# An attention, feed-forward and expert kernel on 8 cores: float32 weight loads with on-chip casts, and a reordered expert stage

## What was changed

**Start.** Weights come as float32 in blocks of 256 columns through Sync's queue into a ring of five buffers FS, in the order of `WJOBS`, and are cast by VectorE (`vcast`), ScalarE (`scast`) and GpSimd (`gcast`); a load waits for the cast of the block five before it. The first eight x tiles come as float32 as well. The semaphore of the first wait, `d_c0`, counts three constants; `bdm` and `maskc` count on `d_c1`, the other four are issued behind all weights. Slots 0 to 2 make no V products; slot 3 makes all eight, last, into two banks by turns. `xsq(4)` stands earlier. The Wo and controller loads move from the start to slot 4.

**Experts.** The rounds follow `RND`, so that tiles 0 to 15 aren't read in the last two. SE has its slot index outside. The f2 blocks are loaded from 40 finished f1 pairs on, in parts, into freed space; the tiles of YR that they overwrite are loaded again later (`ylload`). `f1pair(7, ...)` and `f2blk(0, ...)` alternate. `pmd` is laid out so that PX is one transfer with 4 KB per partition. MG and PX[0] are loaded during the rounds, memsets and the first two BD are made during rounds 6 and 7. There are four output buffers of their own, and ScalarE's order in the pairs is another.

```diff
+RND = ((0, 0), (0, 1), (1, 1), (1, 0), (2, 0), (3, 0), (2, 1), (3, 1))
+    WJOBS = tuple((m, b) for b in range(4) for m in ("G", "Q", "K")) + tuple(("V", b) for b in range(4))
+    VCASTS = (("Q", 0), ("Q", 1), ("Q", 2), ("Q", 3), ("V", 2), ("V", 3))
+    SCASTS = (("G", 0),)
+    GCASTS = (("K", 0), ("G", 1), ("K", 1), ("G", 2), ("K", 2), ("G", 3), ("K", 3), ("V", 0), ("V", 1))
 # tensor_A
-        e.wait_ge(S["d_const"], 16 * NCONST)
+        e.wait_ge(S["d_c0"], 16 * 3)
...
+            if s == 3:
+                for i in range(8):
+                    if i == 0:
+                        e.wait_ge(S["s_q"], 2 * s + 2)
+                    elif i == 1:
+                        e.wait_ge(S["s_k"], 2 * s + 2)
+                    else:
+                        e.wait_ge(S["s_v"], i - 1)
+                    vproj((P1, P0)[i % 2], i // 4, i % 4)
 # tensor_C
-        for pr in range(8):
-            f1pair(7, pr)
         for b in range(8):
+            if b < 4:
+                f1pair(7, 2 * b)
+                f1pair(7, 2 * b + 1)
             f2blk(0, b)
 # vector_A, in slot s behind state()
+            if s < 3:
+                vcast("Q", s + 1)
 # gpsimd_A, in slot s ahead of the multiplies
+            if s < 3:
+                gcast("G", s + 1)
+                if s == 0:
+                    rinv(4)
+                gcast("K", s + 1)
+            if s == 3:
+                gcast("V", 0)
+                gcast("V", 1)
+            if s == 4:
+                allcast(e)
 # sync_prog
+        def wfload(j):
+            m, b = WJOBS[j]
+            if j >= 5:
+                e.wait_ge(*wcast(*WJOBS[j - 5]))
+            e.dma_start(out=FS[j % 5][:, :, :], in_=dW["W" + m.lower()].rearrange("(k p) c -> p k c", p=128)
+                        [:, :, b * 256:(b + 1) * 256]).then_inc(S["d_fs%d" % (j % 5)], 16)
...
+        def pxload(p):
+            e.dma_start(out=PX[p % 3].rearrange("p b t -> p (b t)"),
+                        in_=pmd[:, p, :, :].rearrange("e b t -> e () (b t)").broadcast_to([8, 16, 2048])
+                        ).then_inc(S["d_px%d" % (p % 3)], 16)
 # scalar_C
                     ibev(p + 1, 2 * i, 0)
-                    ibev(p + 1, 2 * i + 1, 0)
                     ibev(p + 1, 2 * i, 1)
                 if i == 2:
                     onorm(2 * p)
-            onorm(2 * p + 1)
+                if p > 0 and i == 0:
+                    onorm(2 * p - 1)
+                if p + 1 < NPR:
+                    ibev(p + 1, 2 * i + 1, 0)
```

More of the change, by code:

```diff
@@ L117, in build_nc @@
     XN = [sbt("XN%d" % i, [128, D], BF16) for i in range(2)]
+    sf = contextlib.ExitStack()
+    sbt = sb_in(sf)
+    FS = [sbt("FS%d" % i, [128, NKC, 256], F32) for i in range(5)]
+    XF3 = sbt("XF3", [128, D], F32)
+    sf.close()
+    sbt = sb_in(sa)
     QT = [QT0, sbt("QT1", [128, NHP, TW], BF16)]
@@ L180, in build_nc @@
     sbt = sb_in(sc2)
-    SE = [sbt("SE0", [128, NKC, 16, 128], BF16), SE1]
+    SE = [sbt("SE0", [128, 16, NKC, 128], BF16), SE1]
     sc2.close()
     sbt = sb_in(sc)
-    F2 = [F20] + [sbt("F2%d" % i, [128, 8, D], BF16) for i in (1, 2)]
+    F23 = sbt("F23", [128, 8, D], BF16)
+    IB = [sbt("IB%d" % i, [128, D], BF16)[:, :] for i in range(8)]
     sc.close()
@@ L311, in fproj, with vproj @@
                 i.then_inc(S[done], 1)
-            def vproj(bank, half):
-                if s == 0:
-                    e.wait_ge(S["d_wv1" if half else "d_wv"], 16)
+            def vproj(bank, half, j=j):
+                if s == 3 and j == 0:
+                    e.wait_ge(*wcast("V", 2 * half))
+                    e.wait_ge(*wcast("V", 2 * half + 1))
                 for kc in range(NKC):
@@ L786, in vector_A @@
         hevict(3)
+        vcast("Q", 0)
         for s in range(NSLOT):
@@ L1228, in scalar_A @@
                 lnu(2 * s + 1)
+                if s == 0:
+                    xsq(4)
                 qcopy(2 * s)
@@ L1258, in scalar_A @@
                 ocopy(1)
+            if s >= 4 and pj:
+                vcopy(1)
             if pj:
-                vcopy(1)
                 expqk(2 * s + 1)
+            if s == 3:
+                for i in range(8):
+                    vcopy(i // 4, i % 4)
             if s + 5 < NS:
@@ L1317, in ibev @@
                 e.wait_ge(S["p_sct"], 4 * ((k - IBR) // 8 + 1))
-            e.copy(IB[k % IBR][:, half * 512:(half + 1) * 512], PK[2 * (k % 3) + half][:, :]
+            if k == 0:
+                e.wait_ge(S["p_f1"], 56)
+            if k == 12 and half == 0:
+                e.wait_ge(S["p_f1"], 64)
+            e.copy(IB[k % IBR][:, half * 512:(half + 1) * 512], PK[ibbank(k) + half][:, :]
                    ).then_inc(S["s_ib"], 1)
@@ L1684, in sync_prog @@
-        pxload(0)
-        e.wait_ge(S["g_P"], 100)
-        e.dma_start(out=MG, in_=dC["maskg"]).then_inc(S["d_rx"], 16)
+        for i in range(6):
+            e.wait_ge(S["p_f1"], 40 + 2 * i)
+            if i == 0:
+                e.wait_ge(S["g_P"], 96)
+                e.dma_start(out=MG, in_=dC["maskg"]).then_inc(S["d_rx"], 16)
+                e.wait_ge(S["p_sel"], 96)
+            if i < 4:
+                f2load(YR[:, 8 + 2 * i:10 + 2 * i, :], 1, 2 * i, 2 * i + 2, 1)
+            else:
+                f2load(YR[:, 2 * i - 4:2 * i - 2, :], 2, 2 * i - 8, 2 * i - 6, 2)
```

334 lines of the change are left out of this document (206 added, 128 removed).

## The computation

```python
def rms(x, g): return x * rsqrt(mean(x * x) + 1e-6) * g
def gla(h):                                   # 16 heads of 64
    q, k = l2norm(h @ Wq), l2norm(h @ Wk)
    v, a = h @ Wv, sigmoid(h @ Wg)
    S_t = a_t[..., None] * S_{t-1} + k_t[..., None] * v_t[..., None, :]
    o_t = einsum('bhkv,bhk->bhv', S_t, q_t)
    return o @ Wo
x2 = x + gla(rms(x, g_attn))
h = rms(x2, g_ffn)
y1 = layernorm(x + x2 + (silu(h @ w1) * (h @ w2)) @ w3)
logits = einsum('...btd,des->...btes', groups_of_16(y1), controller) + tie
perm = (logits == max over the 16 tokens of a group)
sel = einsum('...btd,...btes->...besd', grouped, perm)
inner = relu(einsum('...besd,desf->...besf', sel, f1) + bias)
inter = einsum('...besf,esfd->...besd', inner, f2)
out = layernorm(y1 + einsum('...besd,...btes->...btd', inter, perm))
```

## Where the time went without the edit

| | |
|---|---|
| Runs shown | 2129.44 and 2387.77 us, median of the two 2258.6 us |
| Profiled execution | 2127.49 us; span of its slowest core (core 1) 2125.9 us |
| Spans of the 8 cores | 2104.7 to 2125.9 us; granted clock 0.986 to 0.990 |
| Busy share of core 1 | TensorE 93%, VectorE 53%, ScalarE 39%, GpSimd 26% |
| Chain that ended last | TensorE 74%, DMA 7%, VectorE 6%, issue 6% |

### Profiler output for the unedited kernel

How to read it: one execution, slowest core, us unless ns; L and a number is a source line. 1 busy time by engine, 2 the same in 40 slices (tenths; PEclk the granted TensorE clock), 3 DMA queues, 4 the chain that set the end, 5 groups by cost and what they waited for, 6 DMA issues and landing times.

```text
span 2125.9 us, 43701 instructions; the slowest of 8 cores (2104.7 to 2125.9 us)
## 1 busy us (share of the span) xinstructions
PE 1978.3 (93%) x14624; PEld 963.0 (45%) x14624; DVE 1129.0 (53%) x2023; ACT 835.4 (39%) x1518; POOL 556.5 (26%) x755
## 2 busy tenths in 40 slices
PE   1889999999999989999999999999999998958987
PEld 0344444444444444444444444444444446842332
DVE  1567777777777885333323333333424226745666
ACT  1676666666666541202011111202020105835665
POOL 3334444344334340200000010000000013425554
PEclk9999999999999999999999999999999999978999
DMA  8914676745511344660707052010100044254664
GB/s 91 151 22 66 89 97 90 90 71 87 96 41 41 76 156 127 165 110 12 109 26 106 30 67 74 12 50 12 50 12 30 12 149 161 82 134 92 120 123 132
DMA packets 108950, 173.41 MB, mean 82 GB/s; under 512 B 19504, under 2 KB 61104, under 8 KB 106896
## 3 DMA queue, kind: packets, MB, share of 16 engines
q0 software_dynamic: 53200, 84.94, 27.0%
q1 hardware_dynamic: 55536, 85.68, 14.3%
HBM read 189.10 MB, written 75.86 MB: 125 GB/s over the span
## 4 chain that ended last, share of the span: by engine, by line
PE 74%; DMA 7%; DVE 6%; issue 6%; ACT 3%; SPq 2%; POOL 1%; DVEq 0%; ACTq 0%; POOLq 0%
PE PK L603 14%; PE PK L528 13%; PE PK L534 13%; PE PK L309 11%; PE PK L317 5%; PE PK L327 4%; PE PK L662 3%; DMA F<-pmd 2%; DMA fbias<-fb 2%; PE PK L646 1%; SPq L1680 1%; PE PK L717 1%; DVE BF L811 1%; DMA permtm<-c_maskg 1%; DVE AM L843 1%
## 5 line engine op out<-in xcount | busy, mean ns | idle before, releaser
L1282 ACT ACTIVATE SL<-PK 128x512 bf16<-128x512 f32 (+1 forms) x176 | 105.1, 597 | 766.5 <-PE PK L528 740.5
L961 DVE TENSOR_TENSOR UB<-SL,PK 128x512 bf16<-128x512 bf16 x168 | 115.5, 688 | 403.6 <-PE PK L534 398.5
L528 PE MATMUL PK<-H,W 128*128 128x512 bf16 x1344 | 319.4, 381 | 2.1 <-ACT SL L1282 1.7
L534 PE MATMUL PK<-H,W 128*128 128x512 bf16 x1344 | 317.5, 379 | 0.0
L603 PE MATMUL PK<-W,UB 128*128 128x512 bf16 x1408 | 306.5, 379 | 0.0
L603 PEld LDWEIGHTS PK<-W,UB 128*128 128x128 bf16 x1408 | 137.4, 98 | 164.0
L534 PEld LDWEIGHTS PK<-H,W 128*128 128x128 bf16 x1344 | 131.6, 98 | 158.9 <-issue 0.5
L528 PEld LDWEIGHTS PK<-H,W 128*128 128x128 bf16 x1344 | 128.2, 98 | 149.8 <-issue 6.9
L1437 POOL TENSOR_TENSOR QT<-QR,EQ 128x512 bf16<-128x512 bf16 x64 | 74.8, 1168 | 420.4 <-ACT EQ L1209 420.4
L309 PE MATMUL PK<-HT,WQ 128*128 128x512 bf16 x512 | 121.2, 379 | 2.5 <-ACT KR L1179 2.3
L317 PE MATMUL PK<-WV,HT 128*128 128x512 bf16 x512 | 123.2, 384 | 0.3 <-ACT QR L1173 0.2
(11 more groups left out here) (162 smaller groups left out, 3118.0 us busy)
## 6 DMA issues: line engine op xcount, KB each, us to landing
w12d<-w POOLq DMA_DIRECT2D x10, 1024.0 KB, 15.5
W<-w12d POOLq DMA_DIRECT2D x5, 2048.0 KB, 11.9
y<-OU SPq DMA_DIRECT2D x18, 512.0 KB, 10.1
x2d<-permreg SPq DMA_DIRECT2D x32, 256.0 KB, 2.0
xsd<-permreg SPq DMA_DIRECT2D x32, 256.0 KB, 2.5
XSL<-xsd SPq DMA_DIRECT2D x32, 256.0 KB, 2.8
f1d<-f POOLq DMA_DIRECT2D x4, 2048.0 KB, 23.8
f2d<-f POOLq DMA_DIRECT2D x4, 2048.0 KB, 40.8
```

What stands on the lines that cost most here:

```text
L528: i = e.matmul(PK[b1][0:rows, :], W12[:, wslice(0, kc, mc)], H2[t % 2][:, kc, :], start=(kc == 0), stop=(kc == NKC - 1))
L534: i = e.matmul(PK[b2][0:rows, :], W12[:, wslice(1, kc, mc)], H2[t % 2][:, kc, :], start=(kc == 0), stop=(kc == NKC - 1))
L961: e.tensor_tensor(UB[:, mc, :], SL[k % 2][:, :], PK[b2][:, :], ALU.mult).then_inc(S["v_u"], 1)
L1282: e.activation(SL[k % 2][0:rows, :], PK[w12bank(t, mc)[0]][0:rows, :], AF.Silu).then_inc(S["s_silu"], 1)
```

## Expected

Waits for small transfers queued behind others, at the start and before the first scatter, were taken as the winnable time; gains of 25 (start), 22 (transition) and 19 (pairs) make 66 off 2127.5, so 2061 us, range 2046 to 2090.

## Timing with the edit

Run time went down by 2.7%.

The changed kernel takes 2071.05 us (median of 9 runs) where the kernel before took 2128.46 (median of 8 on the same chip): a ratio of 0.973, 95% interval 0.971 to 0.9751, so 57 us faster. Two of the eight executions before and one of the nine after ran with far less granted clock on one die; they are in the medians, and the ratio leaves them out. The profiled execution took 2068.05 us, its 8 cores 2058.5 to 2066.5 us.

The account below looks back on a forecast made before the run.

Parts of the forecast that it names:

- the signs that I had named: Checks from start to last scatter: first product 22 to 28 us, slot 4 from 103 to 108, pairs 180 to 188.
- First product: Start of slot 0: smaller gate constants bring TensorE's first product from 51.67 to 24.5 us, a gain of 27.
- The loads: Float32 weight loads at the start: 3.6 us per 1 MB block, hidden behind ScalarE; upper bound 6 us a block.
- both load rivals: Start: float32 loads pace it at 6 us a block, 2078, chance 0.17; Sync's queue slow, 2151, chance 0.05.
- a sign of being wrong: Slots 1 to 3: a cast that waits for its block would show the forecast wrong, as would a block over 5 us.
- Slots 0 to 3: First four slots with the V products moved last: 80.5 us in place of 79.6, so +1.
- the casts: GpSimd's float32 casts in slots 0 to 3: 10.6 to 13.9 of 16 us, hidden; 1 us allowed over four slots.
- The middle: Between start and expert-stage gap, some 1750 us: the diff was said to leave the work alone.
- Transition: Last select to first scatter: scatter 0 at 1892 in place of 1914.85, a gain of 22 (15 to 24).
- Pairs: First to last scatter: 184 us in place of 203.1 by single transfers and four buffers, gain 19 (13 to 27).
- My 184: Scatter pairs: 184 us taken, near the middle between TensorE's work alone, 176, and core 5's 189.9.
- The end keeps its pace: Rival: evictions and stores, not PX, hold the pairs, and f2 parts are late; 2079, chance 0.13.

Follow-up runs that it names:

- gate_only: The kernel before with only the constants split, so that the first wait counts cols, ident and ga; ratio 0.9871 to the kernel before.
- gate_expert: The kernel before with split constants and the expert part of the change, keeping the old casting loads and V products in each slot; ratio 0.9633.
- v_last: Split constants, new expert stage and old casting loads, with the V products of slots 0 to 2 moved behind slot 3; 2066.73 us, ratio 0.9623.
- short_all: The changed kernel with GpSimd's casts of G and K blocks 1 to 3 and all four V casts cut to 32 columns; slots 0 to 3 took 85.3 us.
- x4_early: Split constants, new expert stage, old casting loads and V in each slot, with x tile 4 loaded and squared earlier; 2055.67 us, ratio 0.957.
- px_late: The changed kernel with the first permutation tile and the scatter mask loaded behind the last f1 pair; ratio 0.9781 to the kernel before.
- px_eight: The changed kernel with eight transfers in 512-byte pieces for each pair's permutation tiles and pmd by token, as before; 2118.6 us, ratio 0.985 to the changed kernel.
- expert_only: The kernel before with the expert part of the change alone, start and slots as before; ratio 0.979 to the kernel before.
- qcast_late: The changed kernel with VectorE's cast of the next Q block moved to the end of its slot; ratio 0.9656 to the kernel before.

## Looking back

### Why the prediction was right, and where it failed

Forecast -66, measured -59 against the same execution; 2061 us said, 2071.05 measured, inside the range. That the sum is close is in part luck: one large miss, 13.3 us in the slots, stands against 8.3 us more than forecast in three other terms. The largest of the three, the transition, has 5.1 us from rounds that I had put at nothing. Of the signs that I had named, the first product, the first scatter (12.8 us behind the last select) and the pairs came as said; slots 1 and 2 (20.1 and 19.2 us, not 15 to 17) and slot 4 (117.27, not 103 to 108) did not.

- **First product:** 24.5 said, 22.45 measured. Right, and for the reason given; `gate_only` shows it alone (21.97).
- **The loads:** right. At 306 GB/s [the window 25 to 50 above] 1 MB takes 3.4 us (3.6 said); both load rivals are out. What a load waited for was the cast that freed its buffer: Sync's queue stood 19.2 us for VectorE's casts of Q and 7.8 for one of G. TensorE waited for no load in slots 0 to 3. But a cast did wait for its block in slot 1 (1.3 us, and 4.7 in slot 0), which I had named as a sign of being wrong; it reached ScalarE as the 2.6 us above at most.
- **Slots 0 to 3, said to cost +1,** is the step that failed, with **the casts, for which I allowed 1 us**. Together +2 was said and +15.3 measured. Slot by slot on core 0, in us:

| | 0 | 1 | 2 | 3 | V part | sum |
|---|---|---|---|---|---|---|
| forecast | 18 | 16 | 16 | 16 | 14.5 | 80.5 |
| `gate_expert`, V in each slot (core 2) | 24.6 | 19.0 | 17.7 | 17.9 | | 79.1 |
| `v_last`: V shifted | 22.4 | 19.1 | 17.1 | 16.8 | 16.3 | 91.7 |
| `short_all`: float32 loads too, casts cut | 18.2 | 16.8 | 16.9 | 17.0 | 16.4 | 85.3 |
| changed kernel | 19.1 | 20.1 | 19.2 | 19.4 | 17.0 | 94.8 |

Read downwards: the shift costs 12.6 (9.5 by `v_last`'s core 1), the float32 loads give back 6.4 (weights no longer late in slots 0 and 1; in part because `short_all` starts later), the casts take 9.5. The medians of all eight cores say the same: 81.4 in `x4_early`, 91.9 in `v_last`, 85.1 in `short_all`, 94.8 in the changed kernel, so 10.5, 6.8 back, and 9.7. My 80.5 misses `short_all` by 4.8, a matter of sizes: 16 for a slot is 17, 14.5 for the V part is 16.4, in part because TensorE idles at the slots' ends and starts again at the lower clock. The other 9.5 are a mechanism that I put a price on in one direction only. I counted what casts add to GpSimd's own slot, 10.6 of 16 us, and that was about right (13.12 of 25 us busy from 50 to 75); I left out that the engine that shares its port with GpSimd carries the slot's chain (UF, scan, RR, LQ). A cast of 2 us on an engine with time to spare stretched VectorE's scan from 1.22 to 2.82 us.

The Trainium skill (SBUF — State Buffer, the section SBUF: two separate sides) says that VectorE and GpSimd arbitrate for one port pair as an exclusive lock: whichever starts first holds it for its whole instruction, and the other waits. The scans' 1774 ns in the mean beside the casts and 1222 without them agree. The prediction named that section and weighed only the cast on VectorE against GpSimd; here it mattered the other way round.

- **The middle:** 1.8 us longer, not looked into.
- **Transition:** -22 said, -25.4 measured. The mechanism was right, and `px_late` shows 7.0 us of it. Of what I had listed as possibly late (the last f2 part, GpSimd's product, BD) nothing was; 5.1 of the gain lie in the rounds, 112.5 to 107.4 us, for which I had counted none.
- **Pairs:** -19 said, -21.9 measured. `px_eight` shows that the form of the transfers is worth 17 us or more there. My 184 left room for a rest that "I can't name"; with the 512-byte pieces put back it is 198.2, with them gone 181.3, although four output buffers stand in both.
- **"The end keeps its pace"** is out: in the changed kernel TensorE is at 0.94 of the stretch from the first scatter (178.13 of 189 us) and no store is late.

### What to carry to other kernels

GpSimd's idle time isn't free while VectorE carries the chain: price work for GpSimd by how long VectorE's instructions beside it get, and look for that in the mean duration by group, not in the waits. Products moved out of slots that another engine paces saved 0.6 to 1.1 us a slot here and cost 16.3 later, part of it in clock that the emptied slots lost. And many small pieces on a queue are paid for by the large transfers behind them; splitting the one semaphore of nine constants brought the whole early start.

### What the runs showed of the hardware

- GpSimd casts 128x2048 from float32 to bfloat16 in 1.89 us undisturbed and in up to 2.96 beside VectorE work; VectorE takes 1.22 for the same, ScalarE 1.90.
- The float32 loads, in 1 KB pieces, ran at 306 GB/s on the core shown, with all eight cores loading.
- For each pair of tiles, 1024 pieces of 512 bytes in place of 128 of 4 KB, the same bytes, raised the landing of a 512 KB store from 3.1 to 8.8 us on core 0 and to 11.1 on core 4.
- In the profiled executions of `expert_only` and `gate_expert` four cores had a mean granted clock of 0.980 to 0.982 and took some 20 us more than the others, at 0.992 to 0.996 (2065 to 2070 us against 2045 to 2050 in `gate_expert`). The profiled executions of the changed kernel and `qcast_late` stayed at 0.992 to 0.994 on all eight cores, and no execution of `x4_early` had such a core. What makes that difference is open. It is why `gate_expert`'s median, 2071.76 us, is no better than `qcast_late`'s 2072.28 on the same chip, although its undisturbed cores are 15 us ahead.
